# Splitting the softmax exponentials around the copy of the next queries and keys, in an attention and expert-mixing layer on one core

### Which function is being tuned?

```python
def _L0_attn_ref(x, W_Q, W_K, W_V, W_O):
    q = jnp.einsum('bsd,hed->bhse', x, W_Q)
    k = jnp.einsum('bsd,hed->bhse', x, W_K)
    v = jnp.einsum('bsd,hed->bhse', x, W_V)
    scores = jnp.einsum('bhse,bhme->bhsm', q, k) * scale
    scores = jnp.where(causal, jnp.float32(-1000000000.0), scores)
    pattern = jax.nn.softmax(scores, axis=-1)
    z = jnp.einsum('bhsm,bhme->bhse', pattern, v)
    return jnp.einsum('bhse,hde->bsd', z, W_O)
...
x = x + _layernorm(_L0_attn_ref(_layernorm(x), W_Q, W_K, W_V, W_O))
x = x + _layernorm(_L0_ffn_ref(_layernorm(x), router_weight, router_bias, expert_bias))
```

### What does the change do?

The function `exponentials` becomes two, one for each query block. DVE raises a new semaphore behind the first block's extreme, and the first exponential waits for that one instead of for both. From unit 16 on, ACT's order is first exponential of U+1, copy of the queries and keys of U+2, second exponential of U+1. Before unit 16 the two exponentials stay together and only the semaphore of the first differs. The wait for the buffer's last reader (`probs_split`) goes with the first exponential.

```diff
-            def exponentials(U):
+            def first_exponentials(U):
                 if U < UNITS:
                     s = U % 2
                     if on_crossbar(U - 2):
                         act.wait_ge(probs_split, crossbar_count(U - 2))
-                    act.wait_ge(neg_max_ready, U + 1)
+                    act.wait_ge(first_neg_ready, U + 1)
                     nc.scalar.activation(expos[:, s, 0:P], neg_scores[:, s, 0:P], ACT.Exp, bias=neg_max[:, s, 0:1],
                                          scale=-1.0, accum_out=row_sum[:, s, 0:1])
+
+            def second_exponentials(U):
+                if U < UNITS:
+                    s = U % 2
+                    act.wait_ge(neg_max_ready, U + 1)
                     nc.scalar.activation(expos[:, s, P:PCOLS], neg_scores[:, s, P:PCOLS], ACT.Exp,
                                          bias=neg_max[:, s, 1:2], scale=-1.0,
                                          accum_out=row_sum[:, s, 1:2]).then_inc(expos_ready, 1)
+
+            def exponentials(U):
+                first_exponentials(U)
+                second_exponentials(U)
...
+                first_exponentials(U + 1)
                 queries_keys_high(U + 2)
-                exponentials(U + 1)
+                second_exponentials(U + 1)
                 pT_high(U)
...
                     nc.vector.tensor_tensor_reduce(neg_scores[:, s, 0:P], s_ps[:, 0:P], mask[:, P:2 * P], -S_SCALE,
-                                                   HUGE, ALU.add, ALU.min, neg_max[:, s, 0:1])
+                                                   HUGE, ALU.add, ALU.min,
+                                                   neg_max[:, s, 0:1]).then_inc(first_neg_ready, 1)
```

More of the change, by code:

```diff
@@ L236, in layer_kernel @@
         v_split = sem("v_split")
+        first_neg_ready = sem("first_neg_ready")
         neg_max_ready = sem("neg_max_ready")
```

### What does the profiler show before the change?

The page is one execution under the profiler, slowest core; times in us unless marked ns, Lnnn a source line. Parts: engine busy times, 40 slices in busy tenths (PEclk is TensorE's granted clock), DMA queues, the critical chain, the costliest instruction groups (busy, mean ns, idle before and its releaser), DMA issues.

```text
span 277.8 us, 7200 instructions
## 1 busy us (share of the span) xinstructions
PE 260.4 (94%) x2497; PEld 229.2 (82%) x2497; DVE 209.9 (76%) x701; ACT 164.6 (59%) x499; POOL 194.5 (70%) x365
## 2 busy tenths in 40 slices
PE   7988999999999999999999999999999999997672
PEld 7766988898989998889898888888988889986560
DVE  4889999998757775797677766777576887767584
ACT  3876877785756565655556665656665556665130
POOL 4299999965256876577867786787868898666252
PEclk9999999999999999999999999999999999999995
DMA  7995400000022326122333324232432234313001
GB/s 242 400 394 208 156 1 2 0 2 0 4 42 45 59 58 78 39 54 60 76 78 62 61 49 87 51 60 59 90 62 56 41 76 94 66 35 76 2 20 38
DMA packets 46867, 21.40 MB, mean 77 GB/s; under 512 B 42480, under 2 KB 44784, under 8 KB 46832
## 3 DMA queue, kind: packets, MB, share of 16 engines
q1 hardware_dynamic: 46832, 20.95, 30.0%
HBM read 9.67 MB, written 1.05 MB: 39 GB/s over the span
## 4 chain that ended last, share of the span: by engine, by line
PE 65%; POOL 11%; DVE 10%; DMA 6%; ACT 3%; issue 3%; SPq 2%; POOLq 0%; DVEq 0%; ACTq 0%
PE qk_ps L992 21%; PE v_ps L1010 11%; PE o_ps L1046 10%; PE z_ps L1028 6%; PE s_ps L968 5%; DMA pT<-probs 5%; PE s_ps L965 3%; PE z_ps L1032 3%; POOL expos L443 2%; POOL w_lo L433 2%; POOL w_hi L427 2%; POOL w_raw L425 2%; DMA w_raw<-in_weights_dram 1%; PE pT_ps L1046 1%; POOL expos L441 1%
## 5 line engine op out<-in xcount | busy, mean ns | idle before, releaser
L551 ACT ACTIVATE qk_hi<-qk_ps 128x512 f16<-128x512 f32 x63 | 37.3, 593 | 52.8 <-PE qk_ps L992 52.8
L992 PE MATMUL qk_ps<-xT_hi,w_hi 128*128 128x256 f16 x252 | 61.9, 273 | 0.3 <-DVE xT_lo L639 0.2
L992 PE MATMUL qk_ps<-xT_lo,w_hi 128*128 128x256 f16 x252 | 61.9, 273 | 0.0
L794 DVE SCALAR_TENSOR_TENSOR qk_lo<-qk_ps,qk_hi 128x512 f16<-128x512 f32 x63 | 43.3, 688 | 13.9 <-ACT qk_hi L551 13.0
L441 POOL TENSOR_SCALAR expos<-expos,inv_sum 128x128 f32<-128x128 f32 x63 | 23.4, 371 | 42.7 <-DVE inv_sum L809 41.2
L801 DVE SCALAR_TENSOR_TENSOR z_lo<-z_ps,z_hi 128x256 f16<-128x256 f32 x64 | 27.0, 422 | 30.8 <-ACT z_hi L564 30.8
L992 PE MATMUL qk_ps<-xT_hi,w_lo 128*128 128x256 f16 x252 | 48.1, 273 | 0.0
L452 POOL TENSOR_TENSOR probs<-expos,probs 128x384 f16<-128x384 f32 x47 | 43.7, 930 | 4.0
L564 ACT ACTIVATE z_hi<-z_ps 128x256 f16<-128x256 f32 x64 | 24.5, 382 | 24.7 <-PE z_ps L1032 24.4
L1046 PE MATMUL o_ps<-w_hi,z_hi 128*128 128x256 f16 x112 | 30.6, 273 | 2.6 <-DVE z_lo L801 2.6
L1010 PE MATMUL v_ps<-w_hi,xT_hi 128*128 128x256 f16 x128 | 31.4, 273 | 0.4 <-DVE w_lo L625 0.4
(11 more groups left out here) (172 smaller groups left out, 723.4 us busy)
## 6 DMA issues: line engine op xcount, KB each, us to landing
w_raw<-in_weights_dram SPq DMA_DIRECT2D x16, 512.0 KB, 6.1
out_dram<-out_sb SPq DMA_DIRECT2D x8, 128.0 KB, 1.8
x_sb<-in_x_dram SPq DMA_DIRECT2D x3, 256.0 KB, 8.3
pT<-probs SPq DMA_TRANSPOSE x47, 2.8
x_sb<-in_x_dram SPq DMA_DIRECT2D x2, 128.0 KB, 2.3
eb_sb<-in_expert_b_dram SPq DMA_DIRECT2D x2, 64.0 KB, 8.9
hT<-h_parts SPq DMA_TRANSPOSE x6, 2.4
partsT<-chosen_parts SPq DMA_TRANSPOSE x6, 2.2
```

The costliest lines, as they stand in the source:

```text
L551: nc.scalar.activation(qk_hi[:, U % 2, :], qk_bank(U)[:, :], ACT.Copy, scale=QKV_DOWN).then_inc(qk_hi_done, 1)
L794: nc.vector.scalar_tensor_tensor(out=qk_lo[:, U % 2, :], in0=qk_bank(U)[:, :], scalar=QKV_DOWN, in1=qk_hi[:, U % 2, :], op0=ALU.mult, op1= ...
L992: last = nc.tensor.matmul(qk_bank(U)[:, part * SEQ:(part + 1) * SEQ], w[i][:, h, base + c * P:base + (c + 1) * P], xT[j][:, c, b * SEQ:(b ...
```

### What were the times without the change?

| what | value |
|---|---|
| time, median of 3 runs (lowest, highest) | 281.6 us (280.1, 282.29) |
| profiled execution: time, span | 279.63 us, 277.8 us |
| busy share of the span: PE, DVE, ACT, POOL | 94%, 76%, 59%, 70% |
| PE busy from 85 to 240 us | 153.72 of 155 us |
| PE busy from 240 to 260 us | 17.26 of 20 us |
| granted PE clock from 85 to 260 us | 1.00 |
| ACT waiting for the extreme of the scores, 15 to 85 us | 3.0 us in 4 waits |

### What was predicted before the run?

The prediction took TensorE to bound the kernel from unit 16 to the last few units. Its terms, 0.35 + 0.25 + 0.1 = 0.7 us (0.25%) faster, gave 280.9 us, with a range of 279.6 to 282.3 us.

### Did it help?

The kernel needs nearly the same time, 0.46% less.

The changed kernel took 280.03 us (median of 22 runs, 278.78 to 281.67) against 281.56 us for the kernel before (22 runs, 280.1 to 282.29). The ratio is 0.9954, with a 95% interval of 0.9935 to 0.9973: 1.3 us faster, between 0.8 and 1.8. (The two medians lie 1.5 us apart; what follows goes by the ratio.)

What follows compares the result with a forecast made beforehand.

Steps and rivals of the forecast that it cites:

- TensorE bounds the middle: From 85 to 240 us TensorE is busy for 153.72 of 155 us; only what it waits for can be won.
- The first exponential fits into ScalarE's idle time: Ordinary units: the first exponential's 0.49 us fits into 1.42 us of idle ScalarE, so the copy is hardly delayed.
- The rival: Where VectorE is late, the first exponential holds the copy back: 0.49 us in eight units, 285.5 us; slower by over 1%: 0.06.
- The last unit, 0.35 us: Behind the last projection, the first exponential starts ahead of the second extreme's 0.34 us; nearly all comes off the end.
- The units before 16, 0.1 us: Before unit 16 the earlier semaphore may give a few tenths more; the sum takes 0.1 us.
- The units between, 0.25 us: Reciprocal 0.18 us earlier; three TensorE waits for transposed probabilities give at most 0.5 us, perhaps half of it.

### Why was the prediction right, and which of its terms missed?

The prediction was 280.9 us, within 1% of before, and the time came out at 280.03 us: inside its range of 279.6 to 282.3 us and on the side that was forecast. Its sum was 0.7 us; 1.3 us was measured, with an interval of 0.8 to 1.8. The main cause that the runs show is the semaphore of the first exponential, which no longer waits for the second extreme: it takes 0.33 us off the last unit's chain and 0.11 us off the units before 16. With 0.44 us shown the forecast is in its range partly by luck: the range reaches from 2 us faster to 0.7 us slower, and one term of the sum has nothing in the traces behind it.

- **TensorE bounds the middle.** It was said that only waits of TensorE can be won between 85 and 240 us. Right: twelve units in which TensorE doesn't wait for probabilities take 44.85 us before and 44.86 us after, although the reciprocal of the softmax sums comes 0.26 us earlier in many of them.

- **The first exponential fits into ScalarE's idle time.** Right: the copy of the queries and keys starts as far behind the first extreme in both kernels, from unit 20 to 60 by a median of 0.84 us and a mean of 0.87. It needs the early semaphore: with the new order and the old wait for both extremes, the scores waited for the low part of queries and keys six times instead of once or twice, and no difference in time could be measured (ratio 0.9989, interval 0.9967 to 1.0011). The rival, a copy held back by 0.49 us in eight units, did not come about.

- **The last unit, 0.35 us.** Right to some hundredths in the trace: from the first extreme to the last transposes on TensorE it is 2.77 us instead of 3.10. TensorE's wait for these exponentials falls from 1.5 to 1.1 us. This is the largest piece of the gain that is shown. With the semaphore alone and the old order, which has this piece in full, the kernel was 0.8 us faster (ratio 0.9973, interval 0.9949 to 0.9998). With only the last unit's wait put back, the chain was back at 3.11 us and the change kept 0.6 us (ratio 0.9978, interval 0.996 to 0.9997).

- **The units before 16, 0.1 us.** Right: from unit 11 to unit 15 it is 16.67 us instead of 16.78. (The prediction's text said a few tenths, its sum took 0.1.)

- **The units between, 0.25 us.** This is the term that missed: the traces show nothing of it. It took half of three waits of TensorE for transposed probabilities, at 0.18 us each, because the reciprocal would be that much earlier. In many units it is 0.26 us earlier. But in three of the four units with such a wait in the changed kernel's trace (38, 42 and 58) GpSimd is done with the probabilities as far behind the first extreme as before, within 0.01 us. In the fourth (22) it is done 0.42 us earlier, and TensorE waits as long as before (0.43 and 0.41 us). So those waits are not set by the exponentials. In the chain of waits of the changed kernel the probabilities' transpose of unit 38 goes out behind a small one of the expert mixing (SPq is the queue that issues the transfers):

```profile
165.02 0.35 DVE h_parts L680
...
165.38 1.19 SPq L319
...
166.67 4.66 DMA pT<-probs
```

  The small transpose (1.19 us to issue) leaves only when VectorE has made its input, and GpSimd had the probabilities ready 0.5 us before their own transpose was issued behind it; that one then landed 4.66 us later, where the median is 2.8. It is the same with all three such waits in the first trace of the kernel before and all four in the first of the changed one: a small transpose was issued just ahead, the probabilities had been ready for 0.3 to 1.6 us, and their transpose landed 4.0 to 4.7 us after its issue. Exponentials that end earlier don't move this. Nor were the waits 1.2 us in general: two traces of the kernel before have 1.2 and 2.4 us of them, two of the changed kernel 2.0 and 3.2, and that of the kernel with only the last unit's wait put back 1.4.

What stays open: of the 1.3 us the traces show 0.33 + 0.11 = 0.44 us at fixed places. The measured interval, 0.8 to 1.8 us, leaves at least 0.3 us, and by its middle 0.9 us, that no trace shows; where that comes from is not known. Two traces of each kernel can't show a difference of that size in waits that differ by 1.2 us between two executions of one kernel. A different granted clock doesn't explain it: when the change was run again beside the kernel before, its mean over the runs was 0.988 for both (11 and 28 runs). That the rest comes from shorter waits behind the small transposes was only argued: with those transposes taken out of both kernels their medians still differ by 0.97 us, and their ratios to the kernel before (0.9958 and 0.9946) by 0.3 us, which fits either reading. A run of the kernel before in which GpSimd wrote only 32 of the 384 columns of the probabilities' low part, so that their transposes could start earlier, was 2.2 us faster. But its waits for transposed probabilities stayed at 2.4 us while VectorE was busy for 4.7 us less, so it can't tell what earlier probabilities are worth.

### What carries over to other kernels?

Where one instruction waits for a semaphore that stands behind two results and needs only the first, give it a semaphore of its own. Here that cost nothing that the traces show, and it paid where no other work hid the chain, at the end of the pipeline above all. In the middle, where one engine is busy without a break, first look whether the waits that it has left are ended by the chain that you shorten; here the transposes that TensorE waited for stood behind another one in their queue, and earlier data didn't move them. For an effect of half a per cent compare distances inside traces, not the spans of two executions, and take a second trace of the kernel before.

### What did the runs show of the hardware?

- A transpose of the probabilities issued right behind a small transpose landed 4.0 to 4.7 us later in the seven waits looked at, where the median is 2.8 us in every trace, and not by the same time in each execution (unit 38: 4.28 and 4.66 us).

- VectorE and GpSimd slow each other down. The same VectorE instruction (128x256 values) took 0.82 us beside a GpSimd subtraction and 0.38 us where that subtraction was cut short; with a cast beside it, another took 0.75 us and the cast 0.50, or 0.42 us and the cast 0.78.

- The granted clock can fall early at the end. In the trace of the kernel with the semaphore alone, TensorE was busy for 2.53 of the 4 us from 258 to 262 us, and in the next 4 us the mean granted clock was 0.69. In the changed kernel's trace TensorE was busy for 2.13 us in the first of these stretches, and the clock in the next was 1.00. (A row has the stretch, its length, the busy time and count of instructions of PE, PEld, DVE, ACT and POOL, the clock, and the share and rate of DMA.)

```profile
258.00:262.00 4.00, 2.53 (x23) 2.19 (x24) 2.70 (x7) 0.87 (x2) 1.63 (x4) 1.00 0.12 37
262.00:266.00 4.00, 3.06 (x19) 2.59 (x18) 2.16 (x7) 0.38 (x1) 0.83 (x3) 0.69 0.00 0
```

  In the changed kernel:

```profile
258.00:262.00 4.00, 2.13 (x20) 1.83 (x21) 3.11 (x9) 1.26 (x3) 1.24 (x4) 1.00 0.12 37
262.00:266.00 4.00, 3.06 (x31) 2.78 (x29) 2.02 (x7) 0.38 (x1) 1.13 (x3) 1.00 0.00 0
```

  The levels are 1.2 and 2.4 GHz (0.50 and 1.00); a mean of 0.69 is part of each. In the stretch with the lower clock the same busy time holds 19 matrix products instead of 31. The fall comes at another place from one execution to the next: from 258 us on, in steps of 2 us, the first step with a clock under 1.00 starts at 262 us there, at 268 us in the first trace of the kernel before, at 270 us in the changed kernel's and at 272 us in the second trace of before. It goes with the time: of 28 runs of the kernel before on one chip, the three with the lowest mean clock over the span (0.983) took 282.7 to 283.2 us, the four with the highest (0.991 and 0.992) 279.7 to 281.3 us.
